# A recurrent mixer with a routed expert layer: tiles divided 13 and 15 instead of 14 and 14, and another order within the mixer's step

**Trace summary.** The page is one execution under the profiler, slowest core; times in us unless marked ns, Lnnn a source line. Parts: engine busy times, 40 slices in busy tenths (PEclk is TensorE's granted clock), DMA queues, the critical chain, the costliest instruction groups (busy, mean ns, idle before and its releaser), DMA issues.

```text
span 359.8 us, 6323 instructions
## 1 busy us (share of the span) xinstructions
PE 269.4 (75%) x1358; PEld 198.7 (55%) x1359; DVE 249.2 (69%) x928; ACT 218.8 (61%) x543; POOL 250.7 (70%) x288
## 2 busy tenths in 40 slices
PE   4595285584663479999999899999999999988000
PEld 3253053353343269898888697798865555543000
DVE  3888569768779637787444578894465888869734
ACT  6845864764763555565555455565556676868753
POOL 3497778788777777777750177777777777777770
PEclk9967656655685559999999999999999999999655
DMA  4999999910111146777775499978652121224531
GB/s 115 308 294 286 278 258 312 274 57 30 51 53 52 51 134 182 207 214 210 209 201 163 122 241 272 246 204 212 175 129 55 47 55 49 52 52 109 132 99 45
DMA packets 85979, 56.07 MB, mean 156 GB/s; under 512 B 8352, under 2 KB 82368, under 8 KB 85952
## 3 DMA queue, kind: packets, MB, share of 16 engines
q1 hardware_dynamic: 58112, 31.11, 32.0%
q0 software_dynamic: 7168, 14.69, 15.0%
q10 hardware_dynamic: 20672, 9.97, 9.9%
HBM read 25.86 MB, written 29.88 MB: 155 GB/s over the span
## 4 chain that ended last, share of the span: by engine, by line
PE 42%; DVE 20%; POOL 15%; issue 9%; ACT 8%; DMA 5%; SPq 1%; ACTq 1%; POOLq 0%; DVEq 0%
POOL yk L397 15%; PE bank L1430 13%; PE bank L1455 9%; PE bank L1439 5%; PE bank L1425 4%; PE bank L1304 3%; DMA ys_dram<-yb 3%; DVE hT L814 2%; PE bank L1321 2%; PE bank L1335 2%; DVE st L663 2%; ACT yk L602 2%; DVE left L690 1%; PE bank L1328 1%; DVE x_sb L761 1%
## 5 line engine op out<-in xcount | busy, mean ns | idle before, releaser
L397 POOL DMA_INDIRECT yk<-ys_dram,row_ys x112 | 110.4, 986 | 52.9 <-issue 34.1
L385 POOL DMA_INDIRECT xs_dram<-xn_all,row_xs x112 | 111.8, 998 | 35.5 <-issue 33.6
L1430 PE MATMUL bank<-w,xbT 128*128 x304 | 63.8, 333 | 1.0 <-ACT xbT L564 1.0
L1013 DVE TENSOR_TENSOR act_a<-silu,bank 128x192 f32<-128x192 f32 x76 | 26.8, 353 | 37.0 <-ACT silu L567 35.9
L1430 PEld LDWEIGHTS bank<-w,xbT 128*128 128x128 f32 x304 | 48.5, 193 | 1.6 <-issue 1.2
L1455 PE MATMUL bank<-w2s,aT 96*128 x304 | 48.4, 282 | 0.1
L564 ACT COPY xbT<-bank 128x256 f32<-128x256 f32 x76 | 28.2, 372 | 32.1 <-PE bank L1425 30.8
L1455 PEld LDWEIGHTS bank<-w2s,aT 96*128 96x128 f32 x304 | 39.8, 191 | 2.7 <-issue 2.0
L567 ACT ACTIVATE silu<-bank 128x192 f32<-128x192 f32 x76 | 25.1, 330 | 22.6 <-PE bank L1430 21.6
L1022 DVE COPY yb<-bank 128x256 f32<-128x256 f32 x76 | 32.0, 422 | 8.7 <-PE bank L1455 6.5
L602 ACT ACTIVATE yk<-yk,wt_all 128x128 f32<-128x128 f32 x111 | 34.7, 389 | 3.8 <-DMA yk<-ys_dram,row_ys 3.8
(11 more groups left out here) (210 smaller groups left out, 506.8 us busy)
## 6 DMA issues: line engine op xcount, KB each, us to landing
xb<-xs_dram SPq DMA_DIRECT2D x152, 64.0 KB
ys_dram<-yb ACTq DMA_DIRECT2D x76, 128.0 KB
ys_dram<-zeros SPq DMA_DIRECT2D x2, 2560.0 KB, 15.5
xs_dram<-zeros SPq DMA_DIRECT2D x2, 2048.0 KB, 14.6
x_sb<-in_L_attn_x_dram SPq DMA_DIRECT2D x8, 256.0 KB, 5.9
xs_dram<-xn_all,row_xs POOLq DMA_INDIRECT x112, 3.0
yk<-ys_dram,row_ys POOLq DMA_INDIRECT x112, 2.5
w2s<-in_L_ffn_w_dram SPq DMA_DIRECT2D x1, 1536.0 KB, 16.6
```

The costliest lines, as they stand in the source:

```text
L385: pool.indirect_dma_start(out=xs[h], out_offset=bass.IndirectOffsetOnAxis(ap=row_xs[:, j, k:k + 1], axis=0), in_=xn2_all[:, j, :], in_offs ...
L397: pool.indirect_dma_start(out=yk[h][:, j - h * TP, k, :], out_offset=None, in_=ys[h], in_offset=bass.IndirectOffsetOnAxis(ap=row_ys[:, j, ...
L1013: dve.tensor_tensor(act_a[:, o, :, :], silu[:, o, :, :], ps_gu[o][:, 0:4 * I].rearrange("t (b w i) -> t b w i", b=2, w=2)[:, :, 1, :], ALU ...
L1430: ins = pe.matmul(ps_gu[o][:, b * 2 * I:(b + 1) * 2 * I].rearrange("t (w a i) -> t w a i", w=2, a=1), xbT[:, o, b, :], w13[:, :, bass.ds(e ...
```

**Starting point.**

| what | value |
|---|---|
| time, median of 3 runs | 362.82 us (361.75 to 362.88) |
| the profiled execution: its time, its span | 361.74 us, 359.8 us |
| TensorE busy | 269.4 us (75%) |
| GpSimd busy | 250.7 us (70%) |
| DVE busy | 249.2 us (69%) |
| ACT busy | 218.8 us (61%) |
| chain that ended last, by engine | PE 42%, DVE 20%, POOL 15%, issue 9%, ACT 8%, DMA 5% |
| granted TensorE clock at 80 to 100 us, 140 to 160 us | 0.59, 1.00 |

**Task.**

```python
# x: (16, 256, 128); E = 32 experts, K = 4 chosen, inner width 96
def mixer(x, Wi, bi, Wr, br, cap):
    it = sigmoid(x @ Wi.T + bi)
    rt = sigmoid(x @ Wr.T + br)
    at = exp(-8.0 * softplus(cap) * rt)
    gx = sqrt(1.0 - at ** 2) * (it * x)
    # over time: h = a * h + g
    return scan(at, gx)

def ffn(x, gate_w, w1, w3, w2, e_bias):
    scores = sigmoid(x @ gate_w.T)
    topk_ids = top_k(scores + e_bias, 4)
    topk_w = scores[topk_ids]; topk_w = topk_w / sum(topk_w)
    combine = scatter_add(zeros(T, E), topk_ids, topk_w)
    a = silu(einsum('th,ehi->tei', x, w1)) * einsum('th,ehi->tei', x, w3) * combine
    return einsum('tei,eih->th', a, w2)

x = x + layernorm(mixer(layernorm(x)))
x = x + layernorm(ffn(layernorm(x)))
```

**Modification.** The first half routes 13 tiles and the second 15 (TH), so the dense tiles are three of the first half and one of the second, and the last group has three gathered tiles in place of two. In the mixer's step ACT takes the recurrence gate's tanh (gate_r) behind the normalisation, and squares the decay factor itself for every group but the first, where DVE did it. TensorE makes the product of gate_r ahead of the transpositions of hT, where it stood behind those of the layer's input. DVE casts the routing rows of groups 2 to 5 one step later, ahead of the next group's choice.

```diff
-    TH = TP - GT // 2
-    DENSE = [h * TP + TH + i for h in range(HALVES) for i in range(GT // 2)]
+    TH = [TP - 3, TP - 1]
+
+    LEFT = [slice(0, TP - TH[0]), slice(TP - TH[0], GT)]
     GC = GT * P
     SEQ = T
     REGION = TP * P + P
     MAX_BLOCKS = ys[0].shape[0] // P
-    FIXED = TH * K // 2 - BODY
+
+    FIXED = [(n * K // 2 // BODY - 1) * BODY for n in TH]
     EX = E + 1
-    assert C == P and GC % SEQ == 0 and FIXED % BODY == 0 and EX <= P
+    assert C == P and GC % SEQ == 0 and EX <= P
...
-            return GT // 2 if g % GH == GH - 1 else GT
+            return TH[half(g)] - (GH - 1) * GT if g % GH == GH - 1 else GT
...
                 if h:
                     for k in range(K):
-                        gather(h, TP + TH - 2, k, s_yk[G - 1])
+                        for j in range((G - 1) * GT, TP + TH[h] - 1):
+                            gather(h, j, k, s_yk[G - 1])
                     for k in range(K):
-                        gather(h, TP + TH - 1, k, s_three if k < K - 1 else s_fourth)
+                        gather(h, TP + TH[h] - 1, k, s_three if k < K - 1 else s_fourth)
...
             def root(g):
-                if g == 1:
-                    act.wait_ge(a_at2, 1)
+                if g:
+                    act.wait_ge(a_at2, g)
                 else:
-                    act.wait_ge(v_xnT, max(2, g + 1))
+                    act.wait_ge(v_xnT, 2)
                 act.activation(bq[:], at2[:], ACT.Sqrt, bias=decay[:, 4:5], scale=-0.25).then_inc(a_bq, 1)
...
                 a, b, c, e = s + 1, s, s - 1, s - 2
                 if real(c):
                     std_h(c)
-                if real(b):
-                    gate_r(b)
                 if real(e) and e > 0:
                     score(e)
                 if real(c):
                     norm_h(c)
                 if real(b):
+                    gate_r(b)
+                if real(b):
                     factor(b)
+                    if b > 1:
+                        square(b)
                     gate_i(b)
                     root(b)
                 if s == 0:
...
-                for t in range(FIXED):
+                for t in range(FIXED[h]):
                     slot(h, t, t % BODY, stages(t))
-                with act.Fori(FIXED // BODY - 1, most[h] + 2) as q:
+                with act.Fori(FIXED[h] // BODY - 1, most[h] + 2) as q:
...
+                if e in LATE:
+
+                    rows_cast(e - 1)
                 if real(e):
                     best(e)
                     take_out(e)
                     chosen(e)
                 if real(c):
                     add_h(c)
-                if real(b):
-                    square(b)
-                if real(c):
                     stats_1(c)
                     spread_1(c)
                 if real(b):
                     gate(b)
                 if real(e):
                     rows(e)
...
-                    rows_cast(e)
+                    if e + 1 not in LATE:
+                        rows_cast(e)
...
                 if real(a):
                     turn_x(a)
+                    gate_r(a)
                 if real(b):
                     turn_h(b)
                 if real(c):
                     turn_1(c)
-                if real(a):
-                    gate_r(a)
-                if real(c):
                     logits(c)
...
-            rows = gathered(7)
+            rows, n = gathered(7), routed(7) - 1
             done = 3 * (G - 1)
             dve.wait_ge(a_first, G)
-            dve.scalar_tensor_tensor(out=rows[:, 0, 0:2, :], in0=rows[:, 0, 0:2, :], scalar=1.0, in1=rows[:, 0, 2:4, :],
+            dve.scalar_tensor_tensor(out=rows[:, 0:n, 0:2, :], in0=rows[:, 0:n, 0:2, :], scalar=1.0, in1=rows[:, 0:n, 2:4, :],
                                      op0=ALU.mult, op1=ALU.add).then_inc(c_sum, 1)
             dve.wait_ge(c_sum, done + 1)
-            dve.scalar_tensor_tensor(out=rows[:, 0, 0, :], in0=rows[:, 0, 0, :], scalar=1.0, in1=rows[:, 0, 1, :],
+            dve.scalar_tensor_tensor(out=rows[:, 0:n, 0, :], in0=rows[:, 0:n, 0, :], scalar=1.0, in1=rows[:, 0:n, 1, :],
                                      op0=ALU.mult, op1=ALU.add).then_inc(c_sum, 1)
             add_last(6)
```

More of the change, by code:

```diff
@@ L127, in sandwich_kernel @@
         silu, act_a, aT = sb("silu", [P, 2, 2, I]), sb("act_a", [P, 2, 2, I]), sb("aT", [I, 2, 2, P])
-        ys_shift, ys_top = sb("ys_shift", [P, TH, E]), sb("ys_top", [P, TH, 8])
+        ys_shift, ys_top = sb("ys_shift", [P, max(TH), E]), sb("ys_top", [P, max(TH), 8])
         hot, picked = sb("hot", [P, GT, K, E], F16), sb("picked", [P, GT, K, E])
@@ L132, in sandwich_kernel @@
         wsum, winv = sb("wsum", [P, GT]), sb("winv", [P, GT])
-        yk = [sb(f"yk{h}", [P, TH, K, C]) for h in range(HALVES)]
+        yk = [sb(f"yk{h}", [P, TH[h], K, C]) for h in range(HALVES)]
         act_e, up_e, s_e = [at, at2], [bq, gated], [xnT, xn2T]
@@ L147, in sandwich_kernel @@
         rstd3, shift3 = sb("rstd3", [P, TILES + GT]), sb("shift3", [P, TILES + GT])
-        LAST = [(0, TH, GH), (TP, TP + 2 * GT, GH + 2), (TILES, TILES + GT, GH + 3), (TP + 2 * GT, TP + 3 * GT, G),
-                (TP + 3 * GT, TP + TH, G + 1)]
+        LAST = [(0, TH[0], GH), (TP, TP + 2 * GT, GH + 2), (TILES, TILES + GT, GH + 3), (TP + 2 * GT, TP + 3 * GT, G),
+                (TP + 3 * GT, TP + TH[1], G + 1)]
+        LATE = [3, 4, 5, 6]
         ORDER = [0, 1, 2, 3, G, 4, 5, 6, 7]
@@ L229, in steps_value @@
             eng.wait_ge(v_tab, h + 1)
-            return eng.value_load(steps_of[h][0:1, 0:1], min_val=TH * K // SLOTS - 3, max_val=MAX_BLOCKS // SLOTS - 3)
+            return eng.value_load(steps_of[h][0:1, 0:1], min_val=-(-TH[h] * K // SLOTS) - 3, max_val=MAX_BLOCKS // SLOTS - 3)
         def rows_loader(eng, name, n):
@@ L271, in _ @@
                              zeros[:].unsqueeze(1).to_broadcast([P, SLOTS, C])).then_inc(s_pad[h], 16)
-                sp.dma_start(ys[h].rearrange("(n p) c -> p n c", p=P)[:, TH * K:, :],
-                             zeros[:].unsqueeze(1).to_broadcast([P, MAX_BLOCKS - TH * K, C])).then_inc(s_pad[h], 16)
+                sp.dma_start(ys[h].rearrange("(n p) c -> p n c", p=P)[:, TH[h] * K:, :],
+                             zeros[:].unsqueeze(1).to_broadcast([P, MAX_BLOCKS - TH[h] * K, C])).then_inc(s_pad[h], 16)
             sp.dma_start(w13[:, 0, :, :], w1.rearrange("e h i -> h e i")).then_inc(s_wexp, 16)
@@ L281, in blocks @@
                 sp.wait_ge(s_pad[h], 48)
-                sp.wait_ge(s_scat[h], 16 * TH * K)
+                sp.wait_ge(s_scat[h], 16 * TH[h] * K)
                 most = steps_value(sp, h)
@@ L328, in _ @@
                     for h in range(HALVES):
-                        store(h * TP + TH, h * TP + TP)
+                        store(h * TP + TH[h], h * TP + TP)
             sp.wait_ge(s_out, 16 * (G + HALVES))
@@ L487, in turned_1 @@
                 if routed(g) < GT:
-                    act.copy(xd[:, half(g) * 2 * P:(half(g) + 1) * 2 * P], ps_x2T[:, 2 * P:])
+                    act.copy(xd[:, LEFT[half(g)].start * P:LEFT[half(g)].stop * P], ps_x2T[:, routed(g) * P:])
                 act.copy(xn2T[:], ps_x2T[:]).then_inc(a_x2T, 1)
@@ L593, in weighted @@
                     act.wait_ge(s_yk[g], 16 * routed(g) * K)
-                elif j == 0:
-                    act.wait_ge(s_yk[g], 16 * K)
+                elif j < routed(g) - 1:
+                    act.wait_ge(s_yk[g], 16 * (routed(g) - 1) * K)
                 else:
@@ L602, in weighted @@
                     ins = act.activation(row, row, ACT.Identity, scale=wt_all[:, g * GT + j, k:k + 1])
-                if j == routed(g) - 1 or g == G - 1:
+                if j == routed(g) - 1 or g == G - 1 and j == routed(g) - 2:
                     ins.then_inc(a_first, 1)
@@ L613, in norm_last @@
                 act.wait_ge(c_shift, n + 1)
-                for j in (2 * pair, 2 * pair + 1):
+                end = min(2 * pair + 2, routed(g))
+                for j in range(2 * pair, end):
                     t = g * GT + j
@@ L617, in norm_last @@
                                          bias=shift3[:, t:t + 1], scale=rstd3[:, t:t + 1])
-                if 2 * pair + 2 == routed(g):
+                if end == routed(g):
                     ins.then_inc(a_last, 1)
             def between(e):
-                if e < TH:
+                if e < TH[0]:
                     weighted(e // GT, e % GT)
@@ L656, in _ @@
             root_last(4)
-            norm_last(7, 4, 0)
+            for n in range(2):
+                norm_last(7, 4, n)
         @block.vector
@@ L715, in scores_of @@
             def scores_of(e):
-                n, to = half(e), slice(half(e) * GT // 2, (half(e) + 1) * GT // 2)
-                dve.tensor_scalar(share[:, to, :], th_all[:, e * GT + GT // 2:(e + 1) * GT, :], 0.5, 0.5, ALU.mult,
+                n, to = half(e), LEFT[half(e)]
```

(31 more changed lines are left out.)

**Outcome.** The kernel now needs 0.79% more time.

The changed kernel takes 364.82 us (median of 16 runs, 361.86 to 367.81), the kernel before 361.89 us in the runs beside them. The ratio is 1.0079, with a 95% interval of 1.005 to 1.0108: slower by about 2.9 us. 361.2 us had been forecast, from 356 to 366: the time lies within the range and the direction is wrong. The forecast started from the 362.82 us of three runs of the kernel before; sixteen runs of it have a median of 361.89 us, so that the forecast 1.6 us of gain stand against a loss of 2.9 us. The profiled execution took 366.32 us and its span is 364.4 us, 4.6 us over that of before. It is one of the slower ones of its kernel, so its differences are used for where time goes, and medians for how much.

A forecast was written before the change was run, and what follows sets the result against it. With the gather waits gone, ACT and DVE were to set the end. Split terms and -0.4 us for the mixer gave -1.2, rounded up to -1.6 us, from 362.82 us to 361.2 us, between 356 and 366.

The forecast's parts named there:

- The step's chain: Mixer, one group's step over TensorE, ACT and DVE: scores about 0.7 us sooner, xnT copy about 0.6 us later, within 0.2 of 13.33 us.
- ACT's 1.3 us: Mixer step on ACT: tanh (0.69 us) and square (about 0.65 us) come behind the normalisation, ahead of the copy of xnT.
- the mixer's end: End of the mixer stage: between 1 us later and 2 us sooner, entered in the sum as -0.4 us.
- the expert loops: Two routed halves: slots likely 36 and 40 instead of 40 and 36, sum unchanged, so no term of their own.
- The terms for the split: Dense-stage wait -1.7, group 6 wait -1.3, group 3's tile -0.4; last group's scalings +1.2, normalisation +0.4, DVE sums +1.0 us.
- The number of slots: Expert loops: first half likely 36 and second 40, sum unchanged; 1.54 us each in the first half's steady part.
- group 5's gather: Dense stage: this gather comes some 11 us sooner, ACT's 2.54 us wait goes, TensorE gives back about 1.7 us.
- 1.30 us wait ahead of group 6: ACT behind the dense stage: the gather wait before this group goes, -1.3 us in the sum.
- The third tile of the last group: End of the kernel: four more scalings of 0.31 us, 0.4 us of normalisation, about 1 us of DVE sums.
- The gathers' head start: GpSimd: gathers start about 6 us before 205.05, with four fewer of them for the first half.

**Why the prediction was wrong.**

**The main cause.** The change is slower, by 2.9 us, because both of its parts cost time: the new mixer step by itself 1.8 us (14 and 14 tiles, ratio 1.0051, 1.0021 to 1.008) and the 13/15 split by itself 1.2 us (362.58 us, ratio 1.0032, 1.0006 to 1.0058). What makes the step dearer with 14 and 14 tiles is that ACT took the recurrence gate's tanh behind the normalisation and the square of the decay factor, and on ACT both lie in the chain that closes each group's step: the same step with tanh and square left where they had been took 1.7 us less than the kernel before (ratio 0.9957, 0.9926 to 0.9988; 359.3 us). The two operations are thus worth 0.94% or 3.4 us there.

**How far that holds with 13 and 15 tiles.** With the product in its old place, tanh and square on ACT together with the later cast on DVE cost 3 us there too (365.53 us, ratio 1.0133, against 362.58 us, ratio 1.0032). But with the product early, putting tanh and square back gave nothing back (364.92 us, against 364.82 us for the changed kernel). So for the changed kernel itself the loss in the mixer step is shown as a whole (2.9 less the split's 1.2 us is 1.7 us, beside the 1.8 us measured with 14 and 14 tiles), and its share by operation is not. The later cast was never run by itself, and it is in all kernels with either part of the new step.

**The step's chain was read rightly, its length too.** The prediction said that ACT's 1.3 us come in ahead of the copy of xnT, that the product then stands between this copy and the transposition of hT, and that a step would stay within 0.2 us of 13.33 us. In the changed kernel the steps of groups 3 to 6 take 13.58 us on average, and before 13.50 us. The scores came 4.54 us behind the transposition of hT in place of 5.25 us, 0.7 us sooner as forecast. One sum was slightly off: a copy done at 71.35 us and a product of 1.92 us give 73.27 us and not 73.1.

**The step that failed: the mixer's end, put between 1 us later and 2 us sooner (-0.4 in the sum).** It came 2.74 us later in the profiled execution, and the new step alone, forecast with these -0.4 us, cost 1.8 us. I had reckoned one steady step and multiplied. But group 2's step has no gain to set against ACT's work, since its product was early in the kernel before already: 11.72 us became 12.94 us. That is 1.22 us, and it is there in every kernel with tanh and square in the chain (12.94 or 12.95 us) and in none without (11.59 to 11.72 us). From group 6's scan to the first load it is 28.51 us in place of 27.77; this part is less clean, since the split alone has 28.36 there. And 0.44 us had been lost by the scan of group 1, whose code is the same, with the clock at 0.51 from 28 to 32 us where it had been 0.88. The rest, 0.34 us, is that of the four steady steps. These shares are of one profiled execution of each kernel; the new step alone ended the mixer only 1.03 us later in its own.

**The clock was not in the sum.** In the mixer TensorE's granted clock was 0.50 of full speed in the changed kernel from 60 to 110 us, that is 1.2 GHz throughout, and 0.64 in the kernel before, which had stretches at 2.4 GHz. At 1.2 GHz the gate's product takes 2.07 us and at 2.4 GHz 1.12 us, and in the new order the product is part of the chain. With 14 useless transpositions in TensorE's wait for xnT the same step took 12.31 us instead of 13.19, and the kernel 359.99 us instead of 362.82. So the clock is the second condition of the loss: with ACT's work in the chain and a higher clock, nothing is lost against the kernel before (ratio 0.9965, 0.993 to 1.0), which was not run with such transpositions itself. That the changed order by itself lowers the clock is not shown; kernels of either order show 0.57.

The Trainium skill, "TensorE: Matmul & The Clock Gate", section "What's actually happening", has 1.2 and 2.4 GHz as the only two levels, with the low one as the default and as the state of an array that has been idle. This case's 2.07 and 1.12 us for one product agree with two levels; that activity lifts the clock, the run with the useless transpositions shows (0.57 to 0.77). But TensorE was not idle in the changed kernel's mixer: at a clock of 0.50 it was busy for 35.88 of 50 us, and its waits there were of 3.55 us at most.

**The second step that failed: the expert loops, taken as unchanged in sum.** The terms for the split were -1.7, -1.3, -0.4, +1.2, +0.4 and +1.0 us, -0.8 in all, and the split alone measured +1.2 us; the loops were put at nothing, and they became longer. The number of slots is 76 in both, 36 and 40 in place of 40 and 36, as forecast. From the first result to the last it is 2.2 us more (130.75 against 128.57 us). Some 1.3 us of it lie between the halves: from the last result of one to the first of the other it is 7.35 us in place of 6.05, and there the granted clock fell, so that the second half's first four expert products took 1.64 us instead of 0.91. The windows from 186 to 204 us show 0.91 as the clock and 1.00 before. This part is not the split's: the kernel with 14 and 14 tiles and only product and cast moved has the same clock of 0.91 and a gap of 7.58 us there, and the changed kernel with its product put back has 1.00 and 5.91 us. The other 0.9 us are the four slots that moved: 6.5 us came off the first half and 7.4 us went to the second. What makes them dearer there was not tried. The two loops without the gap take 122.30 to 123.51 us in the four profiled kernels with 13 and 15 tiles and 120.21 to 122.52 us in the four with 14 and 14, of which the kernel before is the slowest; on average that is 1.9 us for the split, about what its sum lacked.

**What else the split gives and takes was sized well.** ACT no longer waits 2.54 us for group 5's gather, and the dense stage gave back 2.06 us (1.7 forecast). Of the 1.30 us wait ahead of group 6, with the tile that group 3 no longer normalises, 1.40 us came back (1.7 forecast for both). The third tile of the last group costs 2.61 us from there to the end (2.6 forecast). The gains are 3.5 us, the tile and the loops 4.8 us; that leaves +1.3 us, beside the +1.2 us measured for the split alone. The gathers' head start of 4.4 us was worth nothing beyond the two waits, because the second half's results came 5.45 us later and the gathers waited 6.49 us for them.

**Why the better order would not have saved the changed kernel.** With ACT's part undone in the changed kernel the mixer ended 4.4 us earlier, and still it took 364.92 us. The 13/15 split ends the first half early, and the second half cannot start before its last scatter, issued at 187.27 us, has landed: TensorE waited 2.44 us for its rows, and the first result was sooner by 2.2 us only. With 14 and 14 tiles the first half ends later (196.67 against 191.56 us), and the same order gained 1.7 us against the kernel before. The profile accounts for 2.5 us of difference between these two profiled executions that the medians do not show; this is open. Open too is why product and cast, which gained 1.7 us with 14 and 14 tiles, lost with 13 and 15 (ratio 1.0121 against 1.0032 for the split alone).

**What to carry to other kernels.**

Moving work between engines is priced by the chain that closes the loop, not by how busy either engine is: ACT was busy 61% of the span, yet 1.3 us a group on it cost more than they saved on DVE. Try each part of a combined change alone, since here, with 14 and 14 tiles, one part gained 1.7 us and another lost 3.4, and try it in the setting in which it is to stay: with 13 and 15 tiles the part that had gained did not. Give a stage that is split differently a term of its own, even where its count of slots stays: 76 slots took about 2 us more as 36 and 40. Reckon the first and the last step of a pipeline apart from the steady one, and give the sum for both levels of TensorE's clock where short products lie in the chain.

**What the runs showed of the hardware that I had not expected.**

- Useless transpositions on TensorE, 14 in a wait of 3.2 us, raised the granted clock at 60 to 110 us from 0.57 to 0.77 and took 3.1 us off the kernel.
- A clock of 0.50 held through a stretch in which TensorE was busy for 72% (35.88 of 50 us).
- Between the two expert loops the granted clock (186 to 204 us) was 1.00 in four of the eight profiled kernels, 0.91 in three and 0.81 in the one that waited 2.44 us for its loads. Those with 1.00 and those with 0.91 have almost the same instructions there, and no wait of over 1.2 us for another engine.
